# First and last half-batches of a fused attention and FFN layer: loads, strips, weight mixing, 64-row tiles and own due times

**Trace summary.** How to read it: one execution, slowest core, us unless ns; L and a number is a source line. 1 busy time by engine, 2 the same in 40 slices (tenths; PEclk the granted TensorE clock), 3 DMA queues, 4 the chain that set the end, 5 groups by cost and what they waited for, 6 DMA issues and landing times.

```text
span 1015.2 us, 14474 instructions
## 1 busy us (share of the span) xinstructions
PE 939.6 (93%) x4800; PEld 471.0 (46%) x4800; DVE 686.0 (68%) x2026; ACT 491.6 (48%) x1066; POOL 218.1 (21%) x348
## 2 busy tenths in 40 slices
PE   5568999999999999999999999999999999998496
PEld 3223343445454574455444564455444564463344
DVE  2796889866779686666778686657779676650231
ACT  2235545355771445555762445555762445567111
POOL 2281213012230132022230132012230131012102
PEclk9777999999999999999999999999999999999699
DMA  8746051012310005014310015004310000000000
GB/s 290 166 115 158 1 146 48 16 32 62 96 44 0 2 33 155 18 37 129 95 40 1 1 36 152 17 29 123 91 38 1 1 23 21 1 1 22 1 0 21
DMA packets 61984, 57.49 MB, mean 57 GB/s; under 512 B 9555, under 2 KB 61267, under 8 KB 61779
## 3 DMA queue, kind: packets, MB, share of 16 engines
q1 hardware_dynamic: 61910, 56.56, 19.6%
HBM read 39.36 MB, written 16.78 MB: 55 GB/s over the span
## 4 chain that ended last, share of the span: by engine, by line
PE 77%; DVE 7%; ACT 5%; SPq 4%; DMA 3%; issue 2%; POOL 1%; POOLq 0%; DVEq 0%; ACTq 0%
PE psum_X L1242 22%; PE psum_V L1197 12%; PE psum_X L1157 11%; PE psum_X L1178 10%; PE psum_X L1254 10%; ACT probs L851 3%; PE psum_X L1223 3%; PE psum_X L1129 3%; SPq L688 2%; PE psum_X L1207 1%; DVE psum_X L948 1%; DMA xa<-x 1%; DMA q_stack<-max_parts 1%; PE psum_X L1143 1%; DVE xr L1033 1%
## 5 line engine op out<-in xcount | busy, mean ns | idle before, releaser
L851 ACT ACTIVATE probs<-psum_X 128x512 f32<-128x512 f32 (+3 forms) x768 | 332.0, 496 | 239.1 <-PE psum_X L1178 231.9
L948 DVE CUSTOM_DVE_ANT_0 psum_X<-psum_X,mask 128x128 f32<-128x128 f32 (+3 forms) x512 | 244.6, 505 | 86.0 <-PE psum_X L1157 84.8
L1242 PE MATMUL psum_X<-late,wug 128*128 128x512 f32 x512 | 258.1, 601 | 1.6 <-ACT late L886 0.8
L1157 PE MATMUL psum_X<-k_stack,q_stack 96*128 96x512 bf16 (+3 forms) x768 | 225.7, 335 | 8.0 <-DVE row_max L948 3.0
L1178 PE MATMUL psum_X<-q_stack,k_stack 99*128 99x512 bf16 (+3 forms) x768 | 215.8, 333 | 13.7 <-issue 4.3
L945 DVE TENSOR_REDUCE row_max<-psum_X 128x1 f32<-128x512 f32 x256 | 175.5, 686 | 38.2 <-PE psum_X L1157 36.6
L777 POOL TENSOR_SCALAR_AFFINE_SELECT probs<-probs 128x512 f32<-128x512 f32 x128 | 82.0, 641 | 474.0 <-ACT probs L851 473.5
L1197 PE MATMUL psum_V<-probs,v_ones 128*32 128x512 f32 (+3 forms) x1536 | 147.2, 501 | 2.6 <-ACT probs L851 1.3
L1157 PEld LDWEIGHTS psum_X<-k_stack,q_stack 96*128 96x128 bf16 x768 | 72.1, 99 | 141.3 <-issue 90.8
L1178 PEld LDWEIGHTS psum_X<-q_stack,k_stack 99*128 99x128 bf16 x768 | 72.3, 98 | 125.8 <-issue 56.4
L1254 PE MATMUL psum_X<-wd,hT 128*128 128x256 f32 x512 | 127.6, 380 | 0.9 <-DVE hT L1057 0.9
(11 more groups left out here) (92 smaller groups left out, 663.6 us busy)
## 6 DMA issues: line engine op xcount, KB each, us to landing
k_stack<-k_scratch SPq DMA_DIRECT2D x144, 64.0 KB, 2.2
q_scratch<-parts SPq DMA_DIRECT2D x24, 256.0 KB, 2.7
k_scratch<-parts SPq DMA_DIRECT2D x24, 256.0 KB, 2.7
q_stack<-q_scratch SPq DMA_DIRECT2D x24, 256.0 KB, 5.3
q_stack<-q_scratch SPq DMA_DIRECT2D x96, 64.0 KB, 2.2
xa<-x SPq DMA_DIRECT2D x8, 512.0 KB, 4.3
xr<-x SPq DMA_DIRECT2D x8, 512.0 KB, 4.6
out<-xr SPq DMA_DIRECT2D x16, 256.0 KB, 2.3
```

The lines of the kernel that those rows point to most:

```text
L851: nc.scalar.activation(probs[:, slot, h, columns], src[:, columns], ACT.Exp, scale=DH ** -0.5)\
L948: nc.vector.tensor_tensor_reduce(src[:, 0:keys], src[:, 0:keys], mask[:, CH - keys:CH], 1.0, MASKED, ALU.add, ALU.max, row_max[:, i % 2, c ...
L1157: nc.tensor.matmul(dst[:, 0:keys], q_stack[0:KS, a, head, P * qt - CH * a:P * (qt + 1) - CH * a], k_stack[0:KS, head, k0:k0 + keys], start ...
L1242: last = nc.tensor.matmul(psum[bank][:], wug[:, c, j0:j0 + P], x2T[:, c, :], start=(c == 0), stop=(c == DT - 1))
```

**Old kernel.**

| what | value |
|---|---|
| median of three runs | 1012.61 us |
| profiled execution, own time | 1016.91 us |
| its span | 1015.2 us |
| TensorE busy | 939.6 us, 93% of the span |
| VectorE busy | 686.0 us, 68% |
| ScalarE busy | 491.6 us, 48% |
| GpSimd busy | 218.1 us, 21% |
| mean granted TensorE clock | 0.964 of full speed |
| moved by DMA | 57.49 MB, 57 GB/s in the mean |
| chain that ended last | PE 77%, DVE 7%, ACT 5%, SP queue 4%, DMA 3% |

**Reference program.**

```python
x = x + layernorm(attention(layernorm(x)))      # then
x = x + layernorm(ffn(layernorm(x)))

# attention: 16 heads of 16, causal, k and v from a 64-wide latent
c_q = x @ W_DQ.T;  q = c_q @ W_UQ.T
c_kv = x @ W_DKV.T;  k = c_kv @ W_UK.T;  v = c_kv @ W_UV.T
scores = where(causal, q @ k.T / 4, -inf)        # per head
out = (softmax(scores) @ v) @ W_O.T + b_O

# ffn: fwht is the normalized Walsh-Hadamard transform, inner width 1024
x = fwht(x * SU_ug) / 64
h = silu(x @ W_gate.T * Wscale_gate) * (x @ W_up.T * Wscale_up)     # scales times 64
out = fwht(h * SU_dp) / 64 @ W_down.T * (Wscale_dp * 64)
```

**Modification.** It has six parts.

- Both halves of x of the first batch are loaded at once, into `xr` (where the residual needs them), and normalized from there into `xa`.
- Each part of q and k is stored as soon as it is computed, for 128 features at a time, and copied two or three times on the way to DRAM (`PART_STRIPS`), so that the scratch holds all 96 rows of a head; a load back is then one DMA in place of six. The store writes twice the bytes.
- The FFN weights are loaded to where they stay. The first stage of their mixing is done by a second Hadamard product that accumulates in PSUM (with the negated matrix for a difference), and the first two stages for the down projection by GpSimd; VectorE did three stages of it and the whole of the other. The Hadamard products double, from 12 to 24 of 512 columns.
- k and v are computed in tiles of 64 rows: the latent is held twice, in rows 0 to 63 and 64 to 127, and two products run on the two halves of the array. Before, the 64 unused rows held zeros. The scheduler issues the two next to each other and waits for two free banks.
- The first batch's second half of x, mask, ones and weights are each loaded under a semaphore of their own, and the gate and up products wait for the up and gate weights alone.
- The windows of all streams are moved, the first, second and last batch have windows of their own (`AT_ENDS`), and the projection goes latent, q, k, k, q.

```diff
-STRIPS = [(0, 0), (0, 1), (0, 2), (1, 0), (1, 1), (2, 0)]
-KS = len(STRIPS) * DH
+STRIPS = [(0, 2), (0, 1), (0, 0), (1, 0), (2, 0), (1, 1)]
+NS = len(STRIPS)
+PART_STRIPS = [[slice(0, 3), slice(3, 6, 2), slice(4, 5)], [slice(2, 5), slice(1, 6, 4), slice(0, 1)]]
+KS = NS * DH
...
-QUAD_GROUPS = [[(0, QUADS)], [(quad, quad + 1) for quad in range(QUADS)]]
-MAXIMA_ORDER = [(0, 0), (0, 1), (0, 2), (0, 3), (1, 0), (1, 1), (1, 2), (1, 3)]
+QUAD_GROUPS = [[(0, 2), (2, QUADS)], [(quad, quad + 1) for quad in range(QUADS)]]
+MAXIMA_ORDER = [(0, 0), (0, 1), (0, 2), (1, 0), (0, 3), (1, 1), (1, 2), (1, 3)]
 MAXIMA = [(b,) + turn for b in range(B) for turn in MAXIMA_ORDER]
-FOLDS = (DT * 2 * J // CH, JT // 2)
+FOLDS = (2 * J // CH * DT, JT // 2)
...
-    "project": [(-0.64, -0.51), (-0.30, -0.20)],
-    "values": [(-0.04, 0.00), (0.01, 0.06)],
-    "maxima": [(-0.39, 0.80), (-0.39, 0.80)],
-    "scores": [(0.00, 0.28), (0.40, 1.00)],
-    "context": [(0.02, 0.42), (0.45, 1.04)],
-    "ffn": [(0.37, 0.87), (0.95, 1.44)],
+    "project": [(-0.553, -0.476), (-0.290, -0.237)],
+    "values": [(-0.064, -0.044), (0.010, 0.060)],
+    "maxima": [(-0.407, 0.783), (-0.407, 0.783)],
+    "scores": [(0.012, 0.283), (0.400, 1.000)],
+    "context": [(0.020, 0.413), (0.616, 1.189)],
+    "ffn": [(0.466, 0.960), (1.074, 1.444)],
 }
-SLACK = {"PE": 36.0, "ACT": 80.0, "DVE": 100.0, "Pool": 160.0, "SP": 480.0}
+SLACK = {"PE": 58.0, "ACT": 80.0, "DVE": 80.0, "Pool": 160.0, "SP": 288.0}
 TAIL = {"PE": 205.0, "ACT": 140.0, "DVE": 125.0, "Pool": 95.0, "SP": 100.0}
 SWITCH = 95.0
+TILES = {"pv": "128x32", "k": "64x128", "v": "64x128"}
...
+AT_ENDS = {
+    ("context", 0, 0): (0.020, 0.420), ("ffn", 0, 0): (0.481, 1.170), ("project", 0, 0): (-0.640, -0.250),
+    ("scores", 0, 0): (0.013, 0.240), ("values", 0, 0): (-0.036, -0.016), ("context", 0, 1): (0.450, 1.040),
+    ("ffn", 0, 1): (0.974, 1.464), ("project", 0, 1): (-0.256, -0.156), ("scores", 0, 1): (0.396, 1.000),
+    ("values", 0, 1): (0.034, 0.096), ("project", 1, 0): (-0.640, -0.510), ("project", 1, 1): (-0.288, -0.207),
+    ("context", 3, 0): (0.019, 0.419), ("ffn", 3, 0): (0.386, 1.356), ("project", 3, 0): (-0.640, -0.510),
+    ("scores", 3, 0): (0.122, 0.290), ("values", 3, 0): (-0.043, 0.000), ("context", 3, 1): (0.450, 1.040),
+    ("ffn", 3, 1): (0.978, 1.471), ("project", 3, 1): (-0.284, -0.264), ("scores", 3, 1): (0.348, 0.948),
+    ("values", 3, 1): (0.010, 0.060),
+}
...
-        lo, hi = WINDOWS[stream.split()[0]][a]
+        name = stream.split()[0]
+        lo, hi = AT_ENDS.get((name, b, a), WINDOWS[name][a])
...
-        put("project", b, a, [("xt", b, a, c) for c in range(DT)] + [("q", b, a, dt) for dt in range(DT)]
-            + [("ckv", b, a)] + [("k", b, a, dt) for dt in range(DT)])
+        put("project", b, a, [("xt", b, a, c) for c in range(DT)] + [("ckv", b, a), ("q", b, a, 0)]
+            + [("k", b, a, dt) for dt in range(DT)] + [("q", b, a, 1)])
...
+                if key[0] in ("k", "v") and key[-1] == 0:
+                    if len(closed := sorted(t for t in banks if t is not None)) < 2:
+                        continue
+                    start = max(start, closed[1])
             can.append((start, op))
+        if engine == "PE" and self.program["PE"]:
+            last = self.program["PE"][-1]
+            if last[0] in ("k", "v") and last[-1] == 0:
+                can = [c for c in can if c[1] == last[:-1] + (1,)]
...
-        d_mix = [late[:, 4 * CH * i:4 * CH * (i + 1)] for i in range(2)]
-        scale_dp = late[:, 8 * CH:8 * CH + D]
-        scale_ug = xr[:].rearrange("p a t d -> p (a t d)")
-        w_raw = probs[:, 0:2].rearrange("p i h n -> p (i h n)").rearrange("p (c j) -> p c j", c=DT)
-        w_mix = hT[:].rearrange("p j n -> p (j n)").rearrange("p (c j) -> p c j", c=DT)
+        d_mix = [hT[:, JT * i // 2:JT * (i + 1) // 2].rearrange("p j n -> p (j n)") for i in range(2)]
+        d_raw = wd[:].rearrange("p j d -> p (j d)")
+        scale_ug = late[:, 0:4 * CH]
+        scale_dp = ffn_raw[:, 0]
+        hada, minus_hada = ffn_raw[:, 1, 0:P], ffn_raw[:, 1, P:2 * P]
...
                 kind, rest_ = op[0], op[1:]
                 if kind == "x load":
                     b, a = rest_
-                    if (b, a) != (0, 0):
+                    if b:
                         wait_filled(sp, "xt", *half_before(b, a), DT - 1)
-                    sp.dma_start(xa[:], x_tiles[b, a]).then_inc(xa_loaded, 16)
+                        sp.dma_start(xa[:], x_tiles[b, a]).then_inc(xa_loaded, 16)
+                    else:
+                        sp.dma_start(xr[:, a], x_tiles[b, a]).then_inc(xr_loaded[a], 16)
...
-                    b, a, which = rest_
-                    sp.wait_ge(part2_ready, turn["low", b, a, which, DT - 1] + 1)
-                    for s in range(3):
-                        dst = q_scratch[b][s, a] if which == 0 else k_scratch[b][s, :, :, CH * a:CH * (a + 1)]
-                        sp.dma_start(dst.rearrange("(t h) p n -> (h p) t n", t=DT), parts[:, which, s])\
-                          .then_inc(parts_stored[which], 16)
+                    b, a, which, dt, part = rest_
+                    done = ("hi", "mid", "low")[part]
+                    sp.wait_ge((part0_ready, part1_ready, part2_ready)[part], turn[done, b, a, which, dt] + 1)
+                    heads, strips = slice(H // DT * dt, H // DT * (dt + 1)), PART_STRIPS[which][part]
+                    dst = q_scratch[b][a, heads] if which == 0 else k_scratch[b][heads, :, CH * a:CH * (a + 1)]
+                    dst = dst.rearrange("h (d s) n -> (h d) s n", s=NS)[:, strips]
+                    copies = len(range(*strips.indices(NS)))
+                    sp.dma_start(dst, parts[:, which, part, dt].unsqueeze(1).broadcast_to((P, copies, CH)))\
+                      .then_inc(parts_stored[which][dt], 16)
                 if kind == "q load":
                     b, a, i = rest_
-                    heads = slice(QUAD * quads_in(a, i)[0], QUAD * (quads_in(a, i)[-1] + 1))
+                    quads = quads_in(a, i)
+                    heads = slice(QUAD * quads[0], QUAD * (quads[-1] + 1))
                     if b:
-                        wait_filled(sp, "st", b - 1, a, quads_in(a, i)[-1], KEY_TILES[a][-1], QUAD - 1)
-                    sp.wait_ge(parts_stored[0], 48 * (half(b, a) + 1))
-                    for s, pair in enumerate(STRIPS):
-                        sp.dma_start(q_stack[s:KS:len(STRIPS), a, heads], q_scratch[b][pair[0], a, heads].rearrange("h p n -> p h n"))\
-                          .then_inc(q_loaded[a][i], 16)
+                        wait_filled(sp, "st", b - 1, a, quads[-1], KEY_TILES[a][-1], QUAD - 1)
+                    for dt in range(quads[0] // DT, quads[-1] // DT + 1):
+                        sp.wait_ge(parts_stored[0][dt], 48 * (half(b, a) + 1))
+                    sp.dma_start(q_stack[0:KS, a, heads], q_scratch[b][a, heads].rearrange("h r n -> r h n"))\
+                      .then_inc(q_loaded[a][i], 16)
                 if kind == "k first":
-                    b, a = rest_
-                    keys = slice(CH * a, CH * (a + 1))
-                    sp.wait_ge(parts_stored[1], 48 * (half(b, a) + 1))
-                    for s, pair in enumerate(STRIPS):
-                        sp.dma_start(k_stack[s:KS:len(STRIPS), :, keys], k_scratch[b][pair[1], :, :, keys].rearrange("h p n -> p h n"))\
-                          .then_inc(k_first[a], 16)
+                    b, a, dt = rest_
+                    heads, keys = slice(H // DT * dt, H // DT * (dt + 1)), slice(CH * a, CH * (a + 1))
+                    sp.wait_ge(parts_stored[1][dt], 48 * (half(b, a) + 1))
+                    sp.dma_start(k_stack[0:KS, heads, keys], k_scratch[b][heads, :, keys].rearrange("h r n -> r h n"))\
+                      .then_inc(k_first[a][dt], 16)
                 if kind == "k load":
                     b, a, quad = rest_
                     heads, keys = slice(QUAD * quad, QUAD * (quad + 1)), slice(CH * a, CH * (a + 1))
                     wait_filled(sp, "st", b - 1, NCH - 1, quad, KEY_TILES[NCH - 1][-1], QUAD - 1)
-                    sp.wait_ge(parts_stored[1], 48 * (half(b, a) + 1))
-                    for s, pair in enumerate(STRIPS):
-                        sp.dma_start(k_stack[s:KS:len(STRIPS), heads, keys],
-                                     k_scratch[b][pair[1], heads, :, keys].rearrange("h p n -> p h n"))\
-                          .then_inc(k_loaded[a][quad], 16)
+                    sp.wait_ge(parts_stored[1][quad // DT], 48 * (half(b, a) + 1))
+                    sp.dma_start(k_stack[0:KS, heads, keys], k_scratch[b][heads, :, keys].rearrange("h r n -> r h n"))\
+                      .then_inc(k_loaded[a][quad], 16)
...
+                if kind == "mix":
+                    stage, sign = rest_
+                    a_, z_ = (m.rearrange("p (o two s) -> p o two s", two=2, s=D << stage)
```

(127 more changed lines are left out.)

185 lines of the change are left out of this document (97 added, 88 removed).

**Estimate beforehand.** TensorE was taken to bound the kernel from 100 to 925 us, waiting only at the ends. Gains of 18 (start), 8 (k and v) and 9 us (end) sum to 35, from 1012.6 to 978 us, range 962 to 994.

**Effect.** New time over old: 0.9706, so faster.

The changed kernel takes 981.7 us, the median of four runs (979.28 to 985.26), against 1012.12 us for the kernel before (four runs; the 1012.61 us above is the median of the first three). The ratio is 0.9706, 95% interval 0.9667 to 0.9746: 30.4 us less by the medians.

What follows compares the result with a forecast made beforehand.

Steps and rivals of the forecast that it cites:

- 18 us gained at the start: First 100 us: 33.6 us idle and some 10 lost to low clock; about half of the waiting kept, 18 us gained.
- 8 by k and v on half arrays: k and v products, 29 us: pairs on two array halves save 14.5 us, some 6 given back, 8 us gained.
- 9 at the end: Before the last FFN, 16.4 us idle: down products from the last batch's first half fill it, clock stays up, 9 us.
- a middle that stays: From 100 to 925 us: TensorE busy 808.87 of 825 us, so only fewer or cheaper matmuls help there.
- the early x: Start: second half of x lands late after an 11.79 us transfer; loading it early helps take out most of the waiting.
- the stores by part: Start: with the early x and single loads, claimed to take most of TensorE's waiting out; no size of its own.
- the single loads: Start: first maxima arrive at 93.7 us after 24 small loads issue; single loads help take out most of the waiting.
- The 6 us that changes of tile shape and the wait for two banks were to give back: k and v products: some 6 us of the 14.5 us saved by pairing lost again, leaving 8 us.
- The doubled Hadamard products: Start: 12 more products, 24 instructions at about 0.46 us, put 11 us back, mostly into idle time.
- a starved middle: Slower case, chance 0.03: half-array pairs don't overlap and moved windows starve TensorE by 4% of 825 us: 1020 us.

**Why the prediction was right in sum and wrong in its parts.**

The prediction was 978 us, made of 18 us gained at the start, 8 by k and v on half arrays and 9 at the end, on top of a middle that stays. The measured 981.7 us, 30.4 us less, lies close; the terms do not. That the sum came out is luck: the start was forecast some 10 to 13 us too large and the end 7 to 10 us too small, and the two errors cancel.

**The main cause is the last batch's own due windows.** With those ten windows alone added to the old kernel it took 997.4 us against 1013.3, ratio 0.9845 with an interval of 0.9814 to 0.9877: 15.7 us, half of the whole gain. With them taken out of the changed kernel it took 19.3 us more. Of the rest of the 30.4 us, 6.9 go with k and v on two halves of the array (below), and some 8 are left for the start and all that was not tried alone. The mechanism was foreseen: FFN work of the last batch's first half is kept back and fills TensorE's waits for the last attention chain and the norms, and the clock stays up. The size was not, 9 us. The profile before shows 16.4 us idle between 925 and 962 us at a clock of 0.78. From 890 us to the end TensorE was idle 27.1 us before and 10.4 after, 16.7 less, and 8.5 of what is left lie behind its last product, as before. The last 64 gate and up products went from 29.68 to 27.72 us. So the fill took nearly all of the wait here, not half.

**The start was sized too high.** The step that failed is that the early x, the stores by part and the single loads would take most of TensorE's waiting out, of which 18 us would be left as a gain. With the second product of each Hadamard pair left out, so that TensorE had no more of that work than before, it was idle 31.3 of the first 110 us, where the old kernel was idle 34.0: these parts removed some 3 us of waiting. In the changed kernel it is idle 23.8 us, 10.2 less than before, but its Hadamard products grew by 11.2 us, and that fill is no progress. By the whole account of the profiles: up to 890 us idle time fell by 12.1 us, so some 1 us is left after the added products, and the busy time of the whole kernel fell by 8.8 us, of which k and v account for -13.5 and the products for +11.2, so -6.5 is left for the clock (0.88 in place of 0.81 in the first 100 us) and the rest, about 2 of it in the last FFN. That puts the start at about 5 us by the profiles, where 18 were forecast.

**The early x was misread.** The prediction began with the 11.79 us transfer of the second half of x (16.1 to 27.9 us in the old kernel), behind which TensorE waited 10.7 us, until 34.9 us:

```profile
PE psum_X L1118 <- DVE xa L987: 10.7, 1, 10.7
```

With that load put back behind the transposes of the first half and behind the weights, the changed kernel took 983.4 us, ratio 0.9685, no more than the change. It landed at about 20 us, and its transposes began at 39.0 us (37.3 in the changed kernel), after the first scores for the maxima. So down to a landing at 20 us the early load is worth nothing measurable, and the order, which puts the weights' products and the first maxima ahead of the second half, is the likely reason that the wait is gone. A landing at 28 us, as before, wasn't tried; an estimate from the old kernel, where 7.0 us passed from the landing to the transposes, puts them at about 35 us, still ahead of 37.3.

**The single loads were read rightly, as part of the start.** With the strips placed on the way in, by six loads each, and the change otherwise kept, the kernel took 998.5 us, ratio 0.9832, 12.8 us more. The queue of SyncE took about 0.6 us to issue each small load (a median of 0.596 us for q), and the 4 KB loads of the row maxima stand behind them: TensorE waited 11.3 us for those, and not at all in the changed kernel. The whole start is worth 5 to 8 us, less than this part, so without it the start would have lost time; what the part makes up for there was not tried one by one.

**k and v.** Right that the two halves of the array overlap, and the size near. Their busy time fell from 32.6 to 19.1 us, 13.5 less against 14.5 forecast, and with both products put on the same rows the kernel took 992.0 us, ratio 0.9774, 6.9 us more than the change (2.2 to 11.6 with the uncertainty), against the 8 forecast. The 6 us that changes of tile shape and the wait for two banks were to give back are not shown: TensorE was idle 0.0 us before these products, no run changes the shape alone, and by the profiles 11.8 us of the 12.7 came back.

**The doubled Hadamard products.** They were said to fall mostly into idle time, and do: with one of each two left out the kernel took 979.8 us, ratio 0.9679, 2.7 us less, within the noise, and TensorE's wait for the first k load grew from 2.0 to 8.7 us.

The way it could have ended slower, a starved middle, didn't come: from 100 to 890 us TensorE was idle 14.9 us before and 14.8 after. The three removals that cost anything sum to 39 us, more than the 30.4 gained. Their common term, the ratio of the change, enters three times, and the sum is good only to about 13 us, so this shows no hidden loss, nor rules one out. Not tried alone: the moved middle windows, the order of the projection, and the mixing on GpSimd. GpSimd needs 2.34 us for one sum of 128x1024, where VectorE needed 1.22 us at best. The Trainium skill, "GPSIMD Engine Reference", section 4.1, has elementwise work with two inputs about 2x slower there, and these two numbers agree. The four sums and the load of the weights stand in the chain from 81.7 to 97.0 us, so that part may cost something.

**What to carry to other kernels.**

Where one engine is busy 98% of the middle, give the list scheduler separate due times for the last unit of work: hold back work that has no successor in a hurry, and put it into the latency chains of the last norms. Count an idle slot as gained only if work that was there before moves into it; products that a change adds fill it too. Look at what else stands in the queue that issues the DMAs, as small urgent transfers pay for every issue ahead of them, and write the layout wanted on the way out if that makes one load of six.

**What the runs showed of the hardware that was not expected.**

The same VectorE sum or difference of two 128x1024 float32 operands took 1.22 or about 2.2 us in one kernel, by whether GpSimd was at work when it began. Timeline of the kernel before, with all six of them (start, duration, what):

```profile
43.09 1.22 DVE L1081 TENSOR_TENSOR late<-late 128x1024 f32<-128x1024 f32 x1
43.26 2.06 POOL L770 TENSOR_TENSOR parts<-rest,parts 128x512 bf16<-128x512 f32 x1 [9.32 <-DVE parts L997]
44.23 2.18 DVE L1082 TENSOR_TENSOR late<-late 128x1024 f32<-128x1024 f32 x1
...
47.38 1.22 DVE L1081 TENSOR_TENSOR late<-late 128x1024 f32<-128x1024 f32 x1
48.52 1.22 DVE L1082 TENSOR_TENSOR late<-late 128x1024 f32<-128x1024 f32 x1
49.06 3.23 POOL L756 TENSOR_TENSOR wug<-wug,xr 128x512 f32<-128x512 f32 x2 [3.73 <-ACT wug L808]
...
51.07 2.29 DVE L1081 TENSOR_TENSOR late<-late 128x1024 f32<-128x1024 f32 x1
52.24 2.14 POOL L770 TENSOR_TENSOR parts<-rest,parts 128x512 bf16<-128x512 f32 x1
53.29 2.17 DVE L1082 TENSOR_TENSOR late<-late 128x1024 f32<-128x1024 f32 x1
```

The three that began with GpSimd idle took 1.22 us, also the one at 43.09 us, beside which GpSimd was busy for 1.05 us. The three that began while a GpSimd instruction was running took 2.17 to 2.29 us, and each ended 1.07 to 1.09 us after that instruction (45.32, 52.29 and 54.38 us). It is not the DMA: its share was 1.14 beside the quick sum at 43.09 us, and 1.06 and 0.12 beside the slow ones at 51.07 and 53.29. GpSimd suffers too: its cuts into parts at 43.26 and 52.24 us, begun during a sum, took 2.06 and 2.14 us, where the mean of its 32 is 1.2, and ended 1.01 and 1.02 us after that sum. So in these lines each of the two engines lets the other's running instruction end first.

Two products on half arrays show no gain in their own durations (a median of 641 ns after, 592 before for k); only the union of the pair, 1.13 us for four instructions, shows it. A mean time per instruction would have called the tiles slower.
